# Output matmuls of a chunked complex scan: tile shape, order in the two head groups, and the order of ScalarE's block copies

### Which function is being tuned?

```python
c = jax.lax.complex(qkva[..., 0], qkva[..., 1])
q, k, v, a = (c[..., 0], c[..., 1], c[..., 2], c[..., 3])
...
kv = jnp.einsum('blhd,blhe->blhde', k, v)
kv = kv.at[:, 0].add(a[:, 0, ..., None] * h0)
_, h = jax.lax.associative_scan(comb, (a_e, kv), axis=1)   # h_t = a_t * h_(t-1) + k_t v_t
y = jnp.einsum('blhd,blhde->blhe', q, h)
y2 = jnp.stack([y.real, y.imag], axis=-1).reshape(b, Ls, Hh * Dd * 2)
y2 = jax.nn.silu(y2 @ W_y.T + b_y)
return y2 @ W_out.T + b_out
```

### Which lines change?

ScalarE's copies of blocks go from near 0, near 1, middle 0, middle 1, far 0, far 1 to near 0, middle 0, middle 1, far 0, near 1, far 1, and the counts that TensorE waits for follow. The state part of an output goes from one matmul over all 128 rows per bank, sequence and plane to one over the 64 rows whose columns are not zero, alternating between the group's two banks. All state parts of a group stand together, and so do all score parts, which also alternate between the two column halves. Group 0 makes its score parts first and then its state parts; group 1 the other way round. Group 0's two banks are handed over together, after the last state part.

```diff
@@ -971,12 +971,12 @@
                         if k <= ACT_NEGATES:
                             negate_queries(hg, k - 1)
                     act.wait_ge(*at(zeroed, 6))
-                    for hg in range(HG):
-                        lay_near(hg)
+                    lay_near(0)
                     for hg in range(HG):
                         lay_middle(hg)
-                    for hg in range(HG):
-                        lay_far(hg)
+                    lay_far(0)
+                    lay_near(1)
+                    lay_far(1)
                     act.wait_ge(*at(k_ready, HG * LEVELS))
                     if pre:
                         act.wait_ge(*at(pre_var, 1))
@@ -2267,30 +2267,51 @@
 
                     def outputs(hg):
 
-                        Q3 = Q3s[hg]
-                        pe.wait_ge(*at(hx_ok, 2 * HP * (hg + 1)))
-                        pe.wait_ge(*at(q_ready, 2 * (LEVELS - 1) + hg + 1))
-                        pe.wait_ge(*at(laid, HG + hg + 1))
+                        def y(j, b):
+                            return bank[4 * hg + j][:, b * SEG:(b + 1) * SEG]
+
+                        def from_state(first):
+
+                            pe.wait_ge(*at(hx_ok, 2 * HP * (hg + 1)))
+                            pe.wait_ge(*at(q_ready, 2 * (LEVELS - 1) + hg + 1))
+                            for b in range(B):
+                                for r in range(2):
+                                    for j in range(2):
+                                        two = slice(64 * j, 64 * j + 64)
+                                        i_ = mm(y(j, b), Hx[two, b, r, 2 * j:2 * j + 2].rearrange("p h j -> p (h j)"),
+                                                Q3s[hg][two, 1 + r, b, :], start=(first and b == 0 and r == 0),
+                                                stop=(not first and r == 1), skip_group_check=True)
+                            return i_
+
+                        def from_scores(j, first):
+
+                            for b in range(B):
+                                for r in range(2):
+                                    for i in range(2):
+                                        h = 2 * j + i
+                                        i_ = mm(y(j, b)[64 * i:64 * i + 64],
+                                                V3[:, b, hg * HP + h, 1 - r:3 - r, :].rearrange("p r e -> p (r e)"),
+                                                scores[hg][h][:, b, r, :], start=(first and b == 0 and r == 0),
+                                                stop=(not first and r == 1), skip_group_check=True)
+                            return i_
+
+                        pe.wait_ge(*at(laid, 2 * (hg + 1)))
                         pe.wait_ge(*at(v3_ok, B))
-                        for j in range(2):
-                            for b in range(B):
-                                y = bank[4 * hg + j][:, b * SEG:(b + 1) * SEG]
-                                for r in range(2):
-                                    mm(y, Hx[:, b, r, 2 * j:2 * j + 2].rearrange("p h j -> p (h j)"),
-                                       Q3[:, 1 + r, b, :], start=(r == 0), stop=False, skip_group_check=True)
-                                for i in range(2):
-                                    h = 2 * j + i
-                                    for r in range(2):
-                                        i_ = mm(y[64 * i:64 * i + 64],
-                                                V3[:, b, hg * HP + h, 1 - r:3 - r, :].rearrange("p r e -> p (r e)"),
-                                                scores[hg][h][:, b, r, :], start=False, stop=(r == 1), skip_group_check=True)
-                            i_.then_inc(*up(y_mm))
+                        if hg == 0:
+                            for j in range(2):
+                                from_scores(j, True)
+                            from_state(False).then_inc(y_mm.handle, 2)
+                            y_mm.count += 2
+                        else:
+                            from_state(True)
+                            for j in range(2):
+                                from_scores(j, False).then_inc(*up(y_mm))
 
                     def turn_keys(hg):
 
                         K2 = K2s[hg]
                         pe.wait_ge(*at(k_ready, 2 * (LEVELS - 1) + hg + 1))
-                        pe.wait_ge(*at(laid, HG + hg + 1))
+                        pe.wait_ge(*at(laid, 2 * (hg + 1)))
                         for b in range(B):
                             for r in range(2):
                                 at_ = (2 * (b % 2) + r) * P
```

### What does the profiler show before the change?

The page is one execution under the profiler, slowest core; times in us unless marked ns, Lnnn a source line. Parts: engine busy times, 40 slices in busy tenths (PEclk is TensorE's granted clock), DMA queues, the critical chain, the costliest instruction groups (busy, mean ns, idle before and its releaser), DMA issues.

```text
span 3422.0 us, 77336 instructions
## 1 busy us (share of the span) xinstructions
PE 2651.8 (77%) x33792; PEld 1955.7 (57%) x33792; DVE 1756.1 (51%) x3803; ACT 1196.3 (35%) x2340; POOL 565.7 (17%) x613
## 2 busy tenths in 40 slices
PE   3468778978896987788788968887696669999980
PEld 3344456556545754564565456555545458888870
DVE  4544766395658547664956585476448310000005
ACT  0322453254336324532543264245226212222210
POOL 0004200600250052006001500430000000000006
PEclk8568986888797889869886988898697789999995
DMA  2122201401120122013011201220110055655545
GB/s 80 31 63 56 51 10 49 99 8 45 51 62 9 45 68 51 8 51 96 11 45 45 68 8 45 69 45 2 57 50 2 18 187 195 195 194 194 194 159 169
DMA packets 229985, 247.00 MB, mean 72 GB/s; under 512 B 147408, under 2 KB 187216, under 8 KB 227344
## 3 DMA queue, kind: packets, MB, share of 16 engines
q1 hardware_dynamic: 223504, 225.27, 21.8%
q0 software_dynamic: 6144, 16.79, 1.5%
HBM read 195.88 MB, written 46.14 MB: 71 GB/s over the span
## 4 chain that ended last, share of the span: by engine, by line
PE 65%; DVE 16%; ACT 9%; issue 5%; POOL 2%; DMA 1%; SPq 1%; POOLq 0%; DVEq 0%; ACTq 0%
PE banks L1944 19%; PE banks L2468 8%; PE banks L2487 8%; PE banks L2259 4%; PE banks L2176 3%; PE banks L2279 2%; PE banks L2284 2%; PE banks L1954 2%; PE banks L2211 2%; POOL arena L1884 2%; DVE hT L1525 2%; PE banks L2046 1%; PE banks L2018 1%; PE banks L2087 1%; ACT arena L895 1%
## 5 line engine op out<-in xcount | busy, mean ns | idle before, releaser
L1944 PE MATMUL banks<-hT,ring 128*128 128x512 f32 x640 | 300.1, 626 | 7.8 <-DVE arena L1377 7.8
L1861 POOL DMA_INDIRECT h_d<-h_tok,pos_now x64 | 65.8, 1028 | 1423.0 <-DVE pos_now L1700 1265.6
L2259 PE MATMUL banks<-arena 32*32 32x64 f32 (+2 forms) x6144 | 187.4, 297 | 140.1 <-DVE arena L1533 64.0
L1082 ACT ACTIVATE arena<-banks,arena 128x256 f32<-128x256 f32 x312 | 130.7, 470 | 457.6 <-PE banks L2468 457.6
L2468 PE MATMUL banks<-arena 128*128 128x256 f32 x1248 | 277.5, 381 | 0.0
L2487 PE MATMUL banks<-arena 128*128 128x256 f32 x1248 | 275.7, 379 | 0.0
L2259 PEld LDWEIGHTS banks<-arena 32*32 32x32 f32 (+2 forms) x6144 | 167.1, 177 | 178.2 <-issue 91.2
L2468 PEld LDWEIGHTS banks<-arena 128*128 128x128 f32 x1248 | 238.4, 191 | 33.1 <-issue 0.4
L2259 PE MATMUL banks<-arena,xn 32*32 32x64 f32 (+2 forms) x6144 | 166.2, 287 | 111.5 <-DVE xn L1533 62.0
L2487 PEld LDWEIGHTS banks<-arena 128*128 128x128 f32 x1248 | 234.2, 190 | 30.3
L1944 PE MATMUL banks<-arena,ring 128*128 128x512 f32 x512 | 224.0, 595 | 6.2 <-ACT arena L852 6.2
(11 more groups left out here) (350 smaller groups left out, 4845.2 us busy)
## 6 DMA issues: line engine op xcount, KB each, us to landing
arena<-in_w_ring SPq DMA_DIRECT2D x78, 1024.0 KB, 5.0
ring<-in_w_ring SPq DMA_DIRECT2D x104, 512.0 KB, 4.5
arena<-h_d SPq DMA_DIRECT2D x39, 256.0 KB, 5.3
y_d<-arena SPq DMA_DIRECT2D x39, 256.0 KB, 5.8
n_d<-NA SPq DMA_DIRECT2D x8, 1024.0 KB, 3.8
arena<-n_d SPq DMA_DIRECT2D x16, 512.0 KB, 5.7
u_d<-arena SPq DMA_DIRECT2D x8, 1024.0 KB, 3.8
NA<-u_d SPq DMA_DIRECT2D x32, 256.0 KB, 5.7
```

Of the source, the lines that this page charges most:

```text
L1082: ins_ = act.activation(hid1[:, i % 2, t], bank[pair][:, half * T1:(half + 1) * T1], ACT.Gelu, bias=b1[:, i % 2, t:t + 1])
L1944: i_ = mm(dst, w[:, k, cols_], rhs(src, k), start=(k == 0), stop=(k == n - 1))
L2259: i_ = mm(bank[4 * hg + h][keys, b * width:(b + 1) * width], K2[rows_, r, b, keys], q, start=(r == 0), stop=(r == 1), skip_group_check=True)
```

### How fast was the old version?

| what | value |
|---|---|
| median of 3 runs | 3420.22 us (3411.58 to 3423.36) |
| span of the profiled execution | 3422.0 us |
| busy: PE, DVE, ACT, POOL | 77%, 51%, 35%, 17% of the span |
| chain that ended last | PE 65%, DVE 16%, ACT 9%, issue 5% |
| scores, L2259 (all levels), PE | 187.4 + 166.2 us busy |
| state part of the outputs, L2279, PE | 93.5 us busy, 512 matmuls of 128x128 |
| score part of the outputs, L2284, PE | 42.5 + 44.4 us busy, 1024 matmuls on 128*64 |

### What happened to the run time?

Change in run time: -2.6%.

The changed kernel takes 3320.63 us (median of 4 runs, 3317.4 to 3331.87) against 3416.26 us for the kernel before on the same chip (median of 4 runs, 3411.58 to 3423.36): a ratio of 0.9739, 95% interval 0.9716 to 0.9762, some 89 us (the two medians by themselves lie 96 us apart). A second timing of both in other executions gave 0.9749 (0.9720 to 0.9777), some 86 us. Forecast were 3364 us with a range of 3335 to 3390, 56 us less than the 3420.22 us on record then, so the direction was right and the gain was about 1.6 times the forecast.

The account below looks back on a forecast made before the run. Two serial stretches ending each segment's scan, ruled by ScalarE's copies, then TensorE's outputs, were to shrink: 5.1 plus 2.5 us, 7.6 per segment, 61 over eight, less 5 for the clock, giving 3364 us (80% range 3335 to 3390).

Parts of the forecast that it names:

- The step that bounded the last level by ScalarE's copies: Scan's last level of scores: with group 1's near copy postponed it waits for VectorE; group 0's outputs start 4 us earlier.
- The step that sized the outputs: TensorE's outputs: 32 state matmuls fall from 5.0 to about 2.5 us, a group from 9.86 to 7.3 us.
- The step from group 0 to group 1: Between the groups' outputs: ScalarE takes both banks late, VectorE's norm holds it until about 786.6; group 1 starts 5.1 us earlier.
- The 5 us taken off for a clock that rises later: Deduction from the whole gain: the last level comes in two short bursts, so the clock rises later, costing 5 us.
- The way to the other side: Outputs: 64-row state matmuls don't overlap, sums end later, half clock: about +1 us per segment, 3428 us; slower: 0.03.
- Outputs at half clock: Part of the slower case, in the groups' outputs: they run at half clock; no size of its own.

### Why the gain was larger than predicted

**What made the kernel faster.** The main cause is that the outputs of a head group, which TensorE makes on the path that sets the end, take 5.63 us instead of 9.87. With the new outputs alone the kernel took 3341.1 us, a ratio of 0.9809, 65 us of the 89; with the new order of ScalarE's copies alone it gained 36 us (0.9895), so that the two share a part. The 4.24 us come from three sources of like size:

- *Two row halves at once.* The state part takes 1.99 us as 64-row matmuls on two banks, and 3.68 us when only its matmuls are put back to all 128 rows, in the same order: 1.7 us per group. The kernel with that alone put back took 3339.7 us, 18 to 21 us more (each with about 10 us to either side).
- *State matmuls together.* Those 3.68 us stand against about 5.0 us for the same 32 full-size matmuls in the kernel before, where eight score matmuls stood after every four: 1.3 us.
- *Score matmuls together.* 64 of them took 0.60 us for eight, 4.8 us, and take 3.64 us. Whether the two column halves alternate makes no difference: in turn or not, 3.64 and 3.69 us, and 0.9739 and 0.9743 in time. What is gone is the change of tile shape between them: 1.2 us.

The starts of single matmuls place the lost time. In the kernel before, a state matmul follows the one before it after 0.112 us (median), as in the block of 128-row ones; but from the last state matmul to the first score matmul it is 0.205 us, from the last score to the first state matmul 0.203, and from the first to the second state matmul 0.213. As the four state matmuls between two changes write the same bank and keep the 0.112 us, the lost time isn't that of a bank.

So the last two of the three are one mechanism. In the kernel before, the weight loads of the state matmuls (L2279) found the engine idle 120 times for 22.6 us in all with nothing in the profile to wait for, about 0.19 us each; in the changed kernel (L2281) 16 times for 8.3 us. That idle time is about half of what the changes cost, 2.5 us per group and 41 us over sixteen groups; the rest is in the other starts just named. These are the rows of both, in this order, with time idle and times:

```profile
  issue: 22.6, 120
```

```profile
  issue: 8.3, 16
```

The Trainium skill, "TensorEngine Tiling (Array Packing)", section "Key Properties", says that a change of tiling mode, as against a change of tile, drains TensorE; the trace agrees, with 0.20 us from one shape to the other against 0.112 within one. The Trainium skill, same page, section "Theoretical Speedup", allows up to 2 times for a contraction of 64 rows or less; measured is 3.68 to 1.99 us, 1.85 times.

**Where the path now runs.** The chain that ended last passes through both groups' outputs in the kernel before, but no longer through group 0's in the changed one: while TensorE makes these, the chain lies on VectorE in seven of the eight segments, and on ScalarE's copies in the last. In the second segment it follows VectorE from 755 to 775 us, through queries, keys and the norm, then ScalarE, and joins TensorE at group 1's outputs. These are pieces of that chain in the kernel before, and after the dots in the changed one (start, us, what):

```profile
791.74 0.59 PE banks L2284 x8
792.33 1.04 PE banks L2297 x8
...
772.85 0.35 DVE xn L1533
773.32 1.42 DVE ln_stats L1175 x4
775.44 0.20 ACT ln_std L983
780.75 2.06 PE banks L2281 x32
```

Group 0's outputs end at 773.04, 2.4 us before ScalarE may go on at 775.44. So only part of their gain counts: with the state matmuls put back to all 128 rows they took 7.32 us instead of 5.63, and group 1 started no later, at 91.0 us after the value matmuls against 91.2.

**The step that bounded the last level by ScalarE's copies: right, a little small.** With the near copy of group 1 put off, the last level waits 2.21 us for VectorE instead of 6.82 us for ScalarE. I forecast the outputs of group 0 3.9 us earlier, from the second segment, and there it was 3.9 (82.38 to 78.50 us after the value matmuls). The mean of six segments is 5.0 and, in a second pair of traces (both kernels run again unchanged), 5.4 us: one segment stood for eight, though the segments of a trace differ by 2.5 to 5 us. The new order of copies alone made the kernel 0.9895 of the time before, about 36 us, and brought the outputs only 3.6 us forward; the rest fits that group 0 now starts with its score parts, which don't wait for VectorE's last queries. No run shows that order alone.

**The step that sized the outputs: the one that failed.** I forecast 7.3 us per group and 5.63 were measured. I took 0.155 us for a state matmul and 0.075 for a score matmul as what they cost by themselves, halved the first and kept the second. Both held a share of the shape changes: undisturbed they are 0.115 and 0.057 us (3.68 us over 32, 3.64 over 64). A row of that very trace would have told it: eight full-size transposes in a row start within 0.93 us, 0.116 each:

```profile
792.26 1.09 PE L2297 MATMUL banks<-consts,arena 128*128 128x128 f32 x8
...
793.19 1.04 PE L2297 MATMUL banks<-consts,xn 128*128 128x128 f32 x8
```

The mis-sized term is 1.7 us per group. On the path it is about 1.35 us per segment, in group 1, whose outputs became 3.85 us shorter instead of 2.5.

**The step from group 0 to group 1: right.** I expected that ScalarE would take both banks late and be held by VectorE's next norm, so that group 1 starts 5.1 us earlier. It started 5.6 us earlier in that segment, 6.1 on average. VectorE's norm let ScalarE go on 86.5 us after the value matmuls, where 86.6 were forecast. TensorE's stretch between the groups grew from 5.19 to 8.28 us, so of group 0's 4.24 us only 1.2 arrived.

**The 5 us taken off for a clock that rises later: wrong in its place, near in size by luck.** No run shows a clock that rises later. In the second segment it rose from 0.50 to 1.00 1.0 us before the first output (766.4 us), and in the kernel before 1.4 us before it (781.0); over group 0's outputs it was 1.00 in all eight segments of both. But it fell further on, which the forecast did not have. In five of the first six segments of each of the two traces of the changed kernel the mean granted clock was 0.75 to 0.89 between the groups, where TensorE idles for ScalarE, and 0.85 to 0.98 over group 1's outputs, which took 6.6 to 7.5 us there and 6.49 in the one segment of each trace without a fall. In the kernel before, both stretches stood at 1.00 in these segments. For the third segment, the stretch between the groups and group 1's outputs, in the kernel before and after the dots in the changed one (stretch, length, PE busy and instructions, granted clock, DMA share, GB/s):

```profile
1105.70:1110.90 5.20, 4.17 (x90) 1.00 0.00 0
1110.90:1121.60 10.70, 9.96 (x96) 1.00 0.01 2
...
1074.70:1083.20 8.50, 5.55 (x90) 0.83 0.00 0
1083.20:1090.00 6.80, 6.01 (x99) 0.96 0.01 2
```

Against the segments without a fall this is 0.3 to 0.4 us per segment in group 1's outputs, and at most 0.7 between the groups: an estimate of 2 to 6 us over six segments, which the measured gain already holds.

**The sum.** Forecast were 7.6 us per segment less 5 us, 56 us. Measured are 10.0 us in the first six segments and 15.2 and 13.7 in the last two, 88.6 us in all (85.2 in the second pair of traces), against 89 and 86 us by the ratios. Of the 33 us above the forecast, about 11 are group 1's outputs, 8 its start (6.1 us earlier instead of 5.1), 9 the last two segments, where the outputs of the kernel before met a granted clock of 0.86 and 0.76, and 5 the amount taken off. The order of events was read correctly as far as the start of group 1; the range of 3335 to 3390 us was missed mainly because the sizes came from disturbed rows and from one segment. The way to the other side, row halves that don't overlap, did not happen: they overlap at 1.85 times. Outputs at half clock, the other part of it, happened for a part of group 1's.

**Not of the change.** The first pair of traces differs by 100 us, more than the timed ratio gives. In the first trace of the kernel before, TensorE's first gram matmuls of a segment came in bursts 0.73 us apart, and the stretch from there to the router took 17.3 us; in a second trace of the same kernel it took 14.0, as in every other. What causes the bursts stays open. The scan and some 20 us of bursts make 108 us, so elsewhere that pair differs by 8 us the other way, and the second pair, 98 us apart, by 12 us this way: what a single pair of traces leaves uncertain.

### What carries over to other kernels?

Before halving or keeping a matmul's cost, ask whether its rows stand among rows of another tile shape, and take the cost from a stretch of the same shape alone: here a quarter of both costs was the change of shape, and grouping by shape shortened a group's outputs by 2.5 us, the smaller tiles by 1.7. Where two groups use the same engines in turn, follow the chain again after each saving: here group 0's outputs left it, VectorE took their place, and a further saving in them did not start group 1 sooner. Putting the input that comes last (VectorE's queries) behind the work that doesn't need it brought group 0's outputs 1.4 us forward, but they end 2.4 us before the norm does, so that this is not shown to have saved time. And when the traces differ by more than the timed runs, profile the kernel before once more before a stretch that the change doesn't touch is explained.

### What did the runs show of the hardware?

At a granted clock of 1.00, float32 matmuls of 128 columns cost 0.115 us per instruction over all 128 rows, and 0.062 us each when two banks' 64-row matmuls alternate: these start in twos, 0.007 us apart, a two every 0.112 us. Score matmuls over 128 rows and 64 output columns cost 0.057 us each, whether the two column halves alternate after two instructions or after four. A switch between 128-row state matmuls over all columns and score matmuls over 64 output columns costs 0.16 us on average, 2.55 us for the 16 in a group (9.87 against 7.32 us). In one execution of the kernel before, in six of its eight gram stages (all but the first two), 21 small matmuls took about 5.7 us in bursts of four or five, at a granted clock of 1.00 for most of it; two VectorE operations beside the third segment's bursts (L1211) started 2.06 us apart, and 2.07 in a trace without them.
